# Attention scores: second products on 64 rows, in pairs, and the wide scores at another place in the period

## The chip, the cores and the metric

One core of one Trainium2 chip runs the whole program. The metric is the time of one execution in device microseconds (us). Inside the core, TensorE multiplies matrices, VectorE and ScalarE read its results out of PSUM, POOL (GpSimd) works on SBUF alone, and SP issues most of the DMAs. Each engine takes its instructions in order and waits on semaphores.

## The reference, cut to what matters

The reference is one transformer block for 2 sequences of 512 rows, width 256, in f32: a modulated layer norm, causal attention with 32 query heads and 8 key heads of 64 dimensions with rotary positions, a residual, then a mixture of eight LoRA experts. The change touches the scores:

```python
q = apply_rope(q)
k = apply_rope(k)
logits = jnp.einsum('bhqd,bhkd->bhqk', q, k) * scale
logits = jnp.where(causal, logits, jnp.finfo(dtype).min)
attn = jax.nn.softmax(logits, axis=-1)
```

With two sequences there are 64 heads (numbered m), 16 units u of four heads that share a key head, and four groups of four units that share one fetch of keys.

## The kernel before, in words

**Numbers in two halves.** f32 values are split into a high and a low f16 part, and a product is made of high by high, high by low and low by high. A head has 64 dimensions, so its queries fill all 128 rows of `qT`: the high part in rows 0 to 63, the low part in rows 64 to 127. `kT_h` holds the high part of the keys twice, once in each half of the rows, so that one product over 128 rows gives two of the three terms. `kT_l` holds the low part of the keys in rows 0 to 63 and zeros in rows 64 to 127 (a memset on POOL, line 1658), so that a second product over all 128 rows adds the third term.

**Tiles.** A head's 512 query rows make four tiles of 128. Tile qt needs (qt + 1) * 128 keys, so the products are 128, 256, 384 and 512 columns wide. `FILLS` (line 35) puts them into three fills of a PSUM bank: f = 0 is tile 3 (512 columns), f = 1 is tiles 2 and 0 (384 + 128), f = 2 is tile 1 (256). There are two banks, taken in turns: fill f of head m goes to bank (m + f) % 2. So fill 1 of head m + 1 goes to the bank of fill 2 of head m, and fill 0 of head m + 1 to that of fill 1 of head m.

**Who reads them.** VectorE's `row_max` (line 1384) reads a fill, writes the masked, scaled scores to SBUF with each row's extreme, and counts `maxed` up by one, three times per head. ScalarE takes the exponentials (line 1029), TensorE transposes them (line 574), ScalarE and VectorE make the high and low parts (lines 1036 and 1392), TensorE multiplies them with the values (lines 598 to 602), and VectorE normalises (lines 1401 and 1405).

**The order on TensorE** is written out by hand in one loop over periods n (line 670): the transposes of head n + 1, the values of head n, fill 2 of head n + 2, the period's first projection step (`project`, three products of 512 columns or six of 256), some rarer work, fill 0 of head n + 3, in even periods from 10 on an output product (`output`, twelve products of 256 columns, for n = 52 to 55 in halves), the period's other projection steps, and fill 1 of head n + 3. Periods up to n = 48 have one or two projection steps; then they run out. VectorE's order in a period (line 1422) is: row maxima of fills 0 and 1 of head n + 2, a low part, the normalising of head n, the row maximum of fill 2 of head n + 2, another low part. The normalising waits for the values of head n.

**DMAs.** Rotated queries and keys go to a buffer in HBM and come back in the layout above (`spill_item`, `fetch_item`): one DMA for a unit's queries, three for a group's keys, all in SP's order together with loads of weights and the transposing DMAs of the outputs. Heads 0 and 1 and the first key head come straight from SBUF.

Of the kernel before, what the change touches and what calls it, by code (L numbers as in the profile page):

```python
# [7 lines left out]
F32 = mybir.dt.float32  # L8
# [6 lines left out]
P = 128  # L15
B, S, D = 2, 512, 256
H, KVH, HD = 32, 8, 64
HW = HD // 2
F, E, R = 704, 8, 16
T = S // P  # L20
DK = D // P
G = H // KVH
UNITS = B * KVH
HEADS = B * H
# [29 lines left out]
LATE_AT = 54  # L54
LATE_SPLIT = LATE_AT + 3
WSLOTS = 4
CHUNK_OF = {c: i for i, c in enumerate(CHUNKS)}

SPLIT_AT = [None] * 6 + [-1, 1, 3, 5, 7, 8, 9, 11, 13, 14, 18, 20, 24, 28] + [30 + 2 * i + 2 * (i > 3) for i in range(FFN_CHUNKS)]
# [60 lines left out]
def wait(eng, sem, value):  # L120

    if value < 1:
        return
    eng.wait_ge(sem, value)
# [8 lines left out]
def block_kernel(nc, x, chunks, cos, sin, cT, wmod, gateT, out, spill, gate_rows):  # L133
    ctx = ExitStack()
    with ctx:
# [175 lines left out]
        def q_slot(u, j):  # L311
            return (u % 2) * G + j

        def rotated(eng, it):

            if it < 2:
                eng.wait_ge(rot_dve, it + 1)
            else:
                eng.wait_ge(rot_pool, it - 1)
# [22 lines left out]
        def _(sp):  # L342
# [12 lines left out]
            def fetch_item(it):  # L355

                kind, n = ITEMS[it]
                sp.wait_ge(spilled[it % 2], 16 * (it // 2 + 1))
                rows = spill[it].rearrange("(r j) s -> r j s", j=4)
                if kind == "q":  # L360
                    wait(sp, s_done, 12 * (n - 1))
                    first = 2 if it == 1 else 0
                    at = q_slot(n, 0)
                    sp.dma_start(qT[:, at + first:at + G, :], rows[:, first:]).then_inc(q_landed[n % 2], 16)
                else:
                    wait(sp, s_done, 48 * (n - 1))
                    first = 1 if it == 0 else 0
                    for at in (0, HD):
                        sp.dma_start(kT_h[at:at + HD, n % 2, first:, :], rows[0:HD, first:]).then_inc(k_landed[n % 2], 16)
                    sp.dma_start(kT_l[0:HD, n % 2, first:, :], rows[HD:P, first:]).then_inc(k_landed[n % 2], 16)  # L370

            def transpose_outputs(p):

# [42 lines left out]
            for n in range(FIRST_PERIOD, HEADS):  # L416
# [5 lines left out]
                for it in range(DIRECT, len(ITEMS)):  # L422
                    kind, m = ITEMS[it]
# [24 lines left out]
        def _(pe):  # L448
# [82 lines left out]
                if s == 1:  # L531
                    mm.then_inc(proj_done, 1)

            def scores(m, f):

                u, j = m // G, m % G
                sg, kv = u // 4, u % 4
                bank = S_BANK + (m + f) % 2
                if f == 0:
                    if m < 2:  # L540
                        pe.wait_ge(q_first[m], 64)
                    else:
                        pe.wait_ge(q_landed[u % 2], 16 * (u // 2 + 1))
                    if m == 0:
                        pe.wait_ge(k_first, 96)
                    elif m == 4 or m % 16 == 0:
                        pe.wait_ge(k_landed[sg % 2], 48 * (sg // 2 + 1))
                if m == 0 and f == 1:
                    pe.wait_ge(mod_sb, 2)
                wait(pe, maxed, 3 * m + f - 1)  # L550
                off = 0
                for qt in FILLS[f]:
                    w = (qt + 1) * P
                    c = slice(qt * P, (qt + 1) * P)
                    pe.matmul(ps[:, bank, off:off + w], qT[:, q_slot(u, j), c], kT_h[:, sg % 2, kv, 0:w],  # L555
                              start=True, stop=False)
                    mm = pe.matmul(ps[:, bank, off:off + w], qT[:, q_slot(u, j), c], kT_l[:, sg % 2, kv, 0:w],  # L557
                                   start=False, stop=True)
                    off += w
                mm.then_inc(s_done, 1)  # L560

            def transpose_probs(m):

# [106 lines left out]
            for n in range(FIRST_PERIOD, HEADS):  # L670
                if n == HEADS - 2:
                    pe.wait_ge(op_added, (n - 10) // 2)
                    output(W - 1, 2, out_bank(n))
                if 0 <= n + 1 < HEADS:
                    transpose_probs(n + 1)
                if n == HEADS - 1:
                    pe.wait_ge(fs["lg"], 1)
                    output(W - 1, 3, MISC_BANK)
                if n >= 0:
                    values(n)  # L680
                if 0 <= n + 2 < HEADS:
                    scores(n + 2, 2)
                steps = range(steps_before(n), steps_before(n + 1))
                for step in steps[:1]:
                    project(step)
                if n in XN2_AT:
                    pe.wait_ge(normed, n + 1)
                    transpose_rows(XN2_AT.index(n), PV_BANK, xn2, xnT_mm, T)
                if n == GATES_AT:
                    pe.wait_ge(normed, n + 1)  # L690
                    pe.wait_ge(g_m, 2)
                    pe.transpose(ps[0:2 * B * DK, PV_BANK, 0:P], g_abs[:, :, :, :].rearrange("p i b k -> p (i b k)"), ident[:, :])\
                      .then_inc(turned, 1)
                if n == 56:
                    pe.wait_ge(op_added, (LATE_OUT[1] - 10) // 2 + 1)
                    transpose_rows(0, 6, xn_f[:, 0:T], xnT_mm, B * T)
                    transpose_rows(1, 7, xn_f[:, 0:T], xnT_mm, B * T)
                if n == 60:
                    gate_logits(0)
                if n + 3 < HEADS:  # L700
                    scores(n + 3, 0)
                if n >= 10 and n % 2 == 0 and n < HEADS - 2:
                    if out_bank(n) == PV_BANK:
                        pe.wait_ge(normed, n + 1)
                    else:
                        pe.wait_ge(op_added, (n - 10) // 2)
                        if n == LATE_OUT[0]:
                            pe.wait_ge(raw_out, RAW_COUNT[-1])
                        if n == 58:
                            pe.wait_ge(fs["h2h"], DK)  # L710
                    output((n - 10) // 8, (n - 10) % 8 // 2, out_bank(n), range(2 if n in HALVED else 4))
                if n - 1 in HALVED:
                    output((n - 11) // 8, (n - 11) % 8 // 2, out_bank(n - 1), range(2, 4))
                for step in steps[1:]:
                    project(step)
                if n + 3 < HEADS:
                    scores(n + 3, 1)
                if n == -1:
                    modulation((10, 11), PV_BANK)

# [933 lines left out]
        def _(pool):  # L1654
            pool.memset(eps[:, :], EPS).then_inc(k_ones, 1)
            pool.memset(ident[:, :], 0.0).then_inc(k_ones, 1)
            pool.memset(causal[:, :], 0.0).then_inc(k_ones, 1)
            pool.memset(kT_l[:, :, :, :].rearrange("p a b c -> p (a b c)").bitcast(F32), 0.0).then_inc(k_ones, 1)
            pool.memset(vh[:, :, :, :, HD:HD + 1], 1.0).then_inc(k_ones, 1)
            for e in range(E):  # L1660
                pool.memset(rev[:, e:e + 1], float(E - e)).then_inc(k_ones, 1)
            n_ones = 5 + E
            pool.wait_ge(k_ones, n_ones)
            pool.affine_select(out=ident[:, :], in_=ident[:, :], compare_op=ALU.not_equal, fill=1.0, base=0,
                               pattern=[[-1, P]], channel_multiplier=1).then_inc(k_ones, 1)
# [294 lines left out]
```

## Time and profile before

| | |
|---|---|
| three runs | 451.66, 450.12, 451.03 us |
| median | 451.03 us |
| span of the profiled execution, first to last instruction | 447.9 us |
| a time for the profiled execution beside its span | not listed; the median of the runs lies 3.1 us above the span |
| mean granted TensorE clock | 0.994 |
| score products, lines 555 and 557 | 256 each, four of either in a head |

The profile is of one execution. In it a matmul's end is modelled: its duration holds a tail in which the next one already runs, so the distance between two starts is the time that a product takes in a stream. PE is TensorE, PEld its weight loads, DVE VectorE, ACT ScalarE, SPq SP's DMA issues.

### The profile page before, as it was taken

What the parts mean: (1) busy time and instruction counts of PE and PEld (TensorE: products, weight loads), DVE (VectorE), ACT (ScalarE), POOL (GpSimd) and SP (SyncE); (2) the same over time, 40 slices, a digit from 0 to 9 for tenths busy, and PEclk for the clock granted to TensorE, in tenths of its full rate; (3) what the DMA queues carried; (4) which work ended last, traced back from release to release, by engine and by line L of the source; (5) the groups of instructions that cost most, each with busy time, mean ns of one, the idle gap of its engine ahead of it and who ended that gap; (6) DMA issues with size and microseconds to landing.
All of it is one profiled execution on the core that took longest, in us unless ns stands there. A gap on an engine that the chain in (4) does not pass through costs nothing.

```text
span 447.9 us, 12339 instructions
## 1 busy us (share of the span) xinstructions
PE 427.4 (95%) x4513; PEld 308.2 (69%) x4513; DVE 359.7 (80%) x995; ACT 349.4 (78%) x643; POOL 342.2 (76%) x305
## 2 busy tenths in 40 slices
PE   8989999899999999999999999998999989999994
PEld 4557777687877888778788787886866444554563
DVE  5978798688898889888888998998866778545567
ACT  4688999889899899989989979989846456743441
POOL 5677999997699986769999896874324894486692
PEclk9999999999999999999999999999999999999999
DMA  8466426658132694334349332257110000000001
GB/s 288 153 204 200 135 60 187 141 149 211 26 119 65 186 224 140 100 71 133 95 130 212 98 95 61 84 158 129 25 25 0 1 1 2 0 1 0 25 23 49
DMA packets 57020, 44.86 MB, mean 100 GB/s; under 512 B 35768, under 2 KB 48512, under 8 KB 56960
## 3 DMA queue, kind: packets, MB, share of 16 engines
q1 hardware_dynamic: 56352, 43.41, 35.9%
q8 instruction: 37, 0.61, 0.5%
q10 hardware_dynamic: 608, 0.66, 0.4%
q14 instruction: 23, 0.19, 0.1%
HBM read 23.93 MB, written 11.54 MB: 79 GB/s over the span
## 4 chain that ended last, share of the span: by engine, by line
PE 66%; POOL 12%; DVE 7%; issue 5%; ACT 4%; DMA 3%; SPq 2%; DVEq 0%; ACTq 0%; POOLq 0%
PE ps L574 11%; PE ps L489 10%; PE ps L491 9%; PE ps L490 9%; PE ps L555 5%; PE ps L557 5%; PE ps L820 3%; PE ps L598 3%; PE ps L602 3%; PE ps L600 3%; POOL raw L1686 2%; POOL rot L1686 2%; PE ps L850 2%; POOL rot L1705 2%; POOL on_l L1710 1%
## 5 line engine op out<-in xcount | busy, mean ns | idle before, releaser
L1392 DVE SCALAR_TENSOR_TENSOR pl<-ps,ph 128x512 f16<-128x512 f32 (+1 forms) x128 | 105.1, 821 | 21.9 <-ACT ph L1036 18.5
L1029 ACT ACTIVATE prob<-prob,least 128x512 f32<-128x512 f32 (+3 forms) x256 | 122.5, 554 | 0.0
L1384 DVE CUSTOM_DVE_ANT_0 prob<-ps,causal 128x512 f32<-128x512 f32 (+3 forms) x256 | 117.4, 484 | 5.1 <-PE ps L557 3.9
L1036 ACT ACTIVATE ph<-ps 128x512 f16<-128x512 f32 (+1 forms) x128 | 86.8, 700 | 20.2 <-PE ps L574 17.9
L574 PE MATMUL ps<-ident,prob 128*128 128x128 f32 x640 | 81.8, 274 | 0.7 <-DVE pl L1392 0.6
L555 PE MATMUL ps<-kT_h,qT 128*128 128x512 f16 (+3 forms) x256 | 76.2, 300 | 3.6 <-DVE least L1384 2.7
L574 PEld LDWEIGHTS ps<-ident,prob 128*128 128x128 f32 x640 | 68.9, 141 | 1.9 <-DVE pl L1392 1.3
L557 PE MATMUL ps<-kT_l,qT 128*128 128x512 f16 (+3 forms) x256 | 69.7, 299 | 0.0
L598 PE MATMUL ps<-vh,ph 128*128 128x65 f16 x640 | 64.9, 195 | 0.4 <-DVE pl L1392 0.4
L600 PE MATMUL ps<-vl,ph 128*128 128x64 f16 x640 | 64.9, 193 | 0.0
L602 PE MATMUL ps<-vh,pl 128*128 128x65 f16 x640 | 64.8, 193 | 0.0
L598 PEld LDWEIGHTS ps<-vh,ph 128*128 128x128 f16 x640 | 59.1, 97 | 0.7 <-DVE pl L1392 0.7
L600 PEld LDWEIGHTS ps<-vl,ph 128*128 128x128 f16 x640 | 58.7, 99 | 0.7
L602 PEld LDWEIGHTS ps<-vh,pl 128*128 128x128 f16 x640 | 58.8, 98 | 0.0
L1710 POOL TENSOR_TENSOR on_l<-on,on_h 128x512 f16<-128x512 f32 x31 | 36.1, 1164 | 26.1 <-ACT on_h L1043 26.1
L489 PE MATMUL ps<-hT_h,w_h 128*128 128x512 f16 x128 | 48.5, 379 | 0.3 <-DVE tm L1518 0.2
L491 PE MATMUL ps<-hT_h,w_l 128*128 128x512 f16 x128 | 48.5, 379 | 0.0
L490 PE MATMUL ps<-hT_l,w_h 128*128 128x512 f16 x128 | 48.5, 379 | 0.0
L1675 POOL TENSOR_TENSOR w_l<-wst,w_h 128x512 f16<-128x512 f32 x30 | 35.0, 1169 | 13.4 <-ACT w_h L993 11.0
L1705 POOL TENSOR_TENSOR rot<-rot 128x1024 f16<-128x1024 f32 x18 | 38.5, 2141 | 4.1 <-ACT rot L1008 4.1
L1686 POOL TENSOR_TENSOR raw<-raw,sin_sb 128x1024 f32<-128x1024 f32 x17 | 40.4, 2375 | 0.0
L1762 POOL TENSOR_TENSOR av_l<-av,av_h 128x512 f16<-128x512 f32 x20 | 27.7, 1388 | 16.6 <-ACT av_h L1169 16.5
(224 smaller groups left out, 998.7 us busy)
## 6 DMA issues: line engine op xcount, KB each, us to landing
spill<-rot SPq DMA_DIRECT2D x20, 512.0 KB, 3.2
wst<-chunks SPq DMA_DIRECT2D x30, 256.0 KB, 4.2
qT<-spill SPq DMA_DIRECT2D x15, 512.0 KB, 3.6
kT_h<-spill SPq DMA_DIRECT2D x6, 256.0 KB, 3.8
xs<-x SPq DMA_DIRECT2D x2, 512.0 KB, 5.7
oT<-wmod SPq DMA_DIRECT2D x2, 512.0 KB, 8.8
raw<-chunks SPq DMA_DIRECT2D x4, 256.0 KB, 4.8
out<-xs SPq DMA_DIRECT2D x4, 256.0 KB, 2.1
```

Source lines behind the costliest of these rows:

```text
L489: pe.matmul(o, lh, rh, start=first, stop=False)
L490: pe.matmul(o, lh, rl, start=False, stop=False)
L491: return pe.matmul(o, ll, rh, start=False, stop=last)
L555: pe.matmul(ps[:, bank, off:off + w], qT[:, q_slot(u, j), c], kT_h[:, sg % 2, kv, 0:w], start=True, stop=False)
L557: mm = pe.matmul(ps[:, bank, off:off + w], qT[:, q_slot(u, j), c], kT_l[:, sg % 2, kv, 0:w], start=False, stop=True)
L574: mm = pe.transpose(ps[:, PT_BANK + c // 512, c % 512:c % 512 + P], prob[:, m % 2, c:c + P], ident[:, :])
L598: pe.matmul(ps[:, PV_BANK, at:at + HD + 1], ph[:, m % 2, c:c + P], vh[:, sg % 2, kt, kv, :], start=first, stop=False)
L600: pe.matmul(ps[:, PV_BANK, at:at + HD], ph[:, m % 2, c:c + P], vl[:, sg % 2, kt, kv, :], start=False, stop=False)
L602: mm = pe.matmul(ps[:, PV_BANK, at:at + HD + 1], pl[:, m % 2, c:c + P], vh[:, sg % 2, kt, kv, :], start=False, stop=last)
L1029: act.activation(prob[:, m % 2, c], prob[:, m % 2, c], ACT.Exp, bias=least[:, m % 2, qt:qt + 1], scale=-1.0).then_inc(exp_done, 1)
L1384: ins = dve.tensor_tensor_reduce(prob[:, m % 2, at:at + w], ps[:, bank, off:off + w], causal[:, S - w:S], -1.0 / HD ** 0.5, 3.0e38, ALU.ad ...
L1392: dve.scalar_tensor_tensor(out=pl[:, m % 2, c], in0=ps[:, PT_BANK:PT_BANK + 3, :].rearrange("p a b -> p (a b)")[:, c], scalar=PROB_SCALE, ...
```

## The change

The second product of every tile now reads 64 rows of `qT` and `kT_l` in place of 128. For tiles 2, 0 and 1 these are rows 0 to 63. From unit 1 on (`SWAPPED = 1`), the queries of tile 3 are fetched with their halves swapped, high part in rows 64 to 127, and the low keys are fetched into both halves of `kT_l`; so tile 3's second product reads rows 64 to 127. Unit 0 keeps the old layout.

Fills 0 and 1 of a head become one function, `scores_wide`, that first waits for the row maxima of all earlier heads (`maxed` 3m) and then makes the first products of tiles 3, 2 and 0 and after them the second ones, tile 3's directly ahead of those of tiles 2 and 0. It stands where fill 0 stood, behind the period's first projection step; nothing of the scores is left at the period's end. Fill 2, `scores_narrow`, keeps its place. In a fill of two tiles only the first product opens the bank's accumulation.

A unit's queries take three DMAs in place of one (unit 0 excepted), a group's keys four in place of three, and the memset of `kT_l` goes.

```diff
+SWAPPED = 1
...
-                    sp.dma_start(qT[:, at + first:at + G, :], rows[:, first:]).then_inc(q_landed[n % 2], 16)
+                    if n < SWAPPED:
+                        sp.dma_start(qT[:, at + first:at + G, :], rows[:, first:]).then_inc(q_landed[n % 2], 16)
+                    else:
+                        sp.dma_start(qT[:, at:at + G, 0:3 * P], rows[:, :, 0:3 * P]).then_inc(q_landed[n % 2], 16)
+                        sp.dma_start(qT[0:HD, at:at + G, 3 * P:S], rows[HD:P, :, 3 * P:S]).then_inc(q_landed[n % 2], 16)
+                        sp.dma_start(qT[HD:P, at:at + G, 3 * P:S], rows[0:HD, :, 3 * P:S]).then_inc(q_landed[n % 2], 16)
...
-                    sp.dma_start(kT_l[0:HD, n % 2, first:, :], rows[HD:P, first:]).then_inc(k_landed[n % 2], 16)
+                        sp.dma_start(kT_l[at:at + HD, n % 2, first:, :], rows[HD:P, first:]).then_inc(k_landed[n % 2], 16)
...
+            def score_tiles(m, f):
...
+                for qt in FILLS[f]:
+                    w = (qt + 1) * P
+                    yield (ps[:, S_BANK + (m + f) % 2, off:off + w], (q_slot(u, j), slice(qt * P, (qt + 1) * P)),
+                           (u // 4 % 2, u % 4, slice(0, w)))
                     off += w
+            def scores_high(m, f):
+                for i, (o, q, k) in enumerate(score_tiles(m, f)):
+                    pe.matmul(o, qT[:, q[0], q[1]], kT_h[:, k[0], k[1], k[2]], start=(i == 0), stop=False, skip_group_check=True)
+            def scores_low(m, f, half):
+                for o, q, k in score_tiles(m, f):
+                    mm = pe.matmul(o, qT[half, q[0], q[1]], kT_l[half, k[0], k[1], k[2]], start=False, stop=True,
+                                   skip_group_check=True)
                 mm.then_inc(s_done, 1)
+            def scores_wide(m):
...
+                wait(pe, maxed, 3 * m)
+                scores_high(m, 0)
+                if u < SWAPPED:
+                    scores_low(m, 0, slice(0, HD))
+                    scores_high(m, 1)
+                else:
+                    scores_high(m, 1)
+                    scores_low(m, 0, slice(HD, P))
+                scores_low(m, 1, slice(0, HD))
+            def scores_narrow(m):
+                wait(pe, maxed, 3 * m + 1)
+                scores_high(m, 2)
+                scores_low(m, 2, slice(0, HD))
...
                 if 0 <= n + 2 < HEADS:
-                    scores(n + 2, 2)
+                    scores_narrow(n + 2)
...
                 if n + 3 < HEADS:
-                    scores(n + 3, 0)
+                    scores_wide(n + 3)
...
                 for step in steps[1:]:
                     project(step)
-                if n + 3 < HEADS:
-                    scores(n + 3, 1)
...
-            pool.memset(kT_l[:, :, :, :].rearrange("p a b c -> p (a b c)").bitcast(F32), 0.0).then_inc(k_ones, 1)
```

## Rows read from the trace of the kernel before

**Rows 1.** The page, busy time, share of the span and instructions by engine.

```profile
PE 427.4 (95%) x4513; PEld 308.2 (69%) x4513; DVE 359.7 (80%) x995; ACT 349.4 (78%) x643; POOL 342.2 (76%) x305
```

**Rows 2.** The page, the chain that ended last, share by engine.

```profile
PE 66%; POOL 12%; DVE 7%; issue 5%; ACT 4%; DMA 3%; SPq 2%; DVEq 0%; ACTq 0%; POOLq 0%
```

**Rows 3.** Stretches: start:end, length, busy us (instructions) by engine, clock, DMA share, GB/s.

```profile
46.00:88.00 42.00, 37.96 (x477) 28.80 (x474) 34.29 (x107) 39.81 (x76) 41.32 (x29) 1.00 0.49 127
88.00:272.00 184.00, 183.97 (x2309) 147.18 (x2308) 162.34 (x503) 165.60 (x309) 158.88 (x114) 1.00 0.49 127
272.00:322.00 50.00, 46.85 (x675) 39.41 (x674) 45.41 (x147) 46.65 (x88) 33.76 (x37) 1.00 0.42 102
```

**Rows 4.** Timeline of period 35: start us, duration us, engine, line, operation, [idle before].

```profile
203.53 0.19 PE L602 MATMUL ps<-vh,pl 128*128 128x65 f16 x1
203.56 0.27 PE L555 MATMUL ps<-kT_h,qT 128*128 128x256 f16 x1
203.76 0.18 DVE L1401 RECIPROCAL rsum<-ps 128x4 f32<-128x4 f32 x1 [0.24 <-PE ps L602]
203.77 0.38 PE L489 MATMUL ps<-hT_h,w_h 128*128 128x512 f16 x1
204.32 0.42 DVE L1384 CUSTOM_DVE_ANT_0 prob<-ps,causal 128x256 f32<-128x256 f32 x1
204.42 0.38 PE L555 MATMUL ps<-kT_h,qT 128*128 128x512 f16 x1
204.64 0.38 PE L557 MATMUL ps<-kT_l,qT 128*128 128x512 f16 x1
204.66 0.08 DVE L1384 DVE_READ_ACCUMULATOR2_ANT least<- 128x1 f32 x1
205.50 0.33 PE L555 MATMUL ps<-kT_h,qT 128*128 128x384 f16 x1
205.66 0.33 PE L557 MATMUL ps<-kT_l,qT 128*128 128x384 f16 x1
205.88 0.22 PE L557 MATMUL ps<-kT_l,qT 128*128 128x128 f16 x1
205.94 1.26 PE L574 MATMUL ps<-ident,prob 128*128 128x128 f32 x10
```

**Rows 5.** Timeline, a wait of tiles 2 and 0 in period 2.

```profile
48.36 0.08 DVE L1384 DVE_READ_ACCUMULATOR2_ANT least<- 128x1 f32 x1
48.50 0.34 PE L555 MATMUL ps<-kT_h,qT 128*128 128x384 f16 x1 [0.68 <-DVE least L1384]
```

**Rows 6.** Timeline, the product with 8 columns of weights and its follower.

```profile
138.19 0.27 PE L692 MATMUL ps<-ident,g_abs 128*8 128x128 f32 x1
138.30 0.38 PE L555 MATMUL ps<-kT_h,qT 128*128 128x512 f16 x1
```

**Rows 7.** Timeline of period 52, with half an output between the scores.

```profile
283.32 0.38 PE L555 MATMUL ps<-kT_h,qT 128*128 128x512 f16 x1
284.20 0.08 DVE L1384 DVE_READ_ACCUMULATOR2_ANT least<- 128x1 f32 x1
284.84 1.26 PE L574 MATMUL ps<-ident,prob 128*128 128x128 f32 x10
```

**Rows 8.** Timeline, TensorE ahead of the output of period 10.

```profile
86.12 0.28 PE L489 MATMUL ps<-w_h,oT 128*128 128x256 f16 x1 [2.18 <-DVE on L1405]
```

**Rows 9.** Timeline, the fetch of the last unit's queries and their first use.

```profile
298.08 0.51 SPq L364 DMA_DIRECT2D qT<-spill  x1
303.81 0.38 PE L555 MATMUL ps<-kT_h,qT 128*128 128x512 f16 x1
```

**Rows 10.** The view of tile qT, DMAs from issue to landing.

```profile
DMA to landing us min/median/max: 1.7/3.5/5.0
```

**Rows 11.** Timeline of the start, POOL's last constant and TensorE's first transposes.

```profile
4.35 0.10 POOL L1671 MEMSET rsum<- 128x4 f32 x1
9.50 1.32 PE L480 MATMUL ps<-ident,prob 128*128 128x128 f32 x8
```

More of the change, by code:

```diff
@@ L312, in q_slot, with q_count @@
             return (u % 2) * G + j
+        def q_count(u):
+            return 16 * sum(1 if v < SWAPPED else 3 for v in range(u % 2, u + 1, 2))
         def rotated(eng, it):
@@ L532, in project @@
                     mm.then_inc(proj_done, 1)
-            def scores(m, f):
+            def score_tiles(m, f):
                 u, j = m // G, m % G
[L537 to L550, printed above, removed]
                 off = 0
@@ L553, in scores @@
                     w = (qt + 1) * P
[L554 to L558, printed above, removed]
-                    off += w
-                mm.then_inc(s_done, 1)
+                    yield (ps[:, S_BANK + (m + f) % 2, off:off + w], (q_slot(u, j), slice(qt * P, (qt + 1) * P)),
+                           (u // 4 % 2, u % 4, slice(0, w)))
+                    off += w
+            def scores_high(m, f):
[5 more added lines that the diff above has]
+                                   skip_group_check=True)
+                mm.then_inc(s_done, 1)
+            def scores_wide(m):
+                u = m // G
+                sg = u // 4
+                if m < 2:
+                    pe.wait_ge(q_first[m], 64)
+                else:
+                    pe.wait_ge(q_landed[u % 2], q_count(u))
+                if m == 0:
+                    pe.wait_ge(k_first, 96)
+                    pe.wait_ge(mod_sb, 2)
+                elif m == 4 or m % 16 == 0:
+                    pe.wait_ge(k_landed[sg % 2], 64 * (sg // 2 + 1))
+                wait(pe, maxed, 3 * m)
[3 more added lines that the diff above has]
+                    scores_high(m, 1)
+                else:
+                    scores_high(m, 1)
[5 more added lines that the diff above has]
+                scores_low(m, 2, slice(0, HD))
             def transpose_probs(m):
@@ L1661, in _ @@
                 pool.memset(rev[:, e:e + 1], float(E - e)).then_inc(k_ones, 1)
-            n_ones = 5 + E
+            n_ones = 4 + E
             pool.wait_ge(k_ones, n_ones)
```

## The prediction

> **What bounds the kernel now.** I read the page's shares first: TensorE is busy 95% of the span, VectorE 80%, ScalarE 78% [rows 1]. Busy shares of a pipelined engine say little, so next comes the chain of waits, of which TensorE holds 66% [rows 2]. The table by stretch says where: from 88 to 272 us TensorE has no idle time at all at full granted clock, while VectorE is busy for 162 of 184 us; from 46 to 88 and from 272 to 322 us it idles 4.0 and 3.2 us [rows 3]. So between 88 and 272 us whatever shortens TensorE's list of work shortens the kernel, and whatever makes it wait lengthens it.
>
> Then the timeline of one period, n = 35 [rows 4]. TensorE starts a product when the columns of the one before have gone in, at 2.4 GHz: three products of 512 columns take 0.65 us (0.216 each), 384 columns 0.16, 128 columns 0.055 (0.06 as rounded). Its order is: last value product (203.53), head 37's narrow scores (203.56 to 203.77), the first projection step (203.77 to 204.42), tile 3's scores of head 38 (204.42 to 204.85), one more step, the scores of tiles 2 and 0 (205.50 to 205.94). Beside it VectorE: it has been idle when the values end, then takes the reciprocal (203.76), the normalising product and the row maximum of the narrow scores (204.32), whose last part ends at 204.66 + 0.08 = 204.74. That maximum frees the bank into which tiles 2 and 0 go next. Now their scores start at 205.50, long after it, and nobody waits.
>
> **The wait.** The new scores_wide waits for `maxed` 3m ahead of tile 3's products as well, and it stands where tile 3's scores stood. TensorE comes there at 204.42 and the maximum ends at 204.74. Where such a wait was real, the product started 0.06 us after the maximum's end (48.36 + 0.08 = 48.44, then 48.50) [rows 5]. So TensorE stands for 204.74 + 0.06 - 204.42 = 0.38 us, and its whole in-order list behind it: output products, the second step, the next head's transposes and values. VectorE cannot come earlier: its three operations start from the end of the value products, which stays where it is in front of the wait. Going through all heads, in 30 of the 39 periods n = 10 to 48 (n = 35 is one of them) the maximum ends 0.31 or 0.32 us after tile 3's scores begin; in 7 it is 0.62 to 0.88 (VectorE was late from the period before, which a slower TensorE lets it make up, so I count 0.32), in one 0.17, in one 3.06. Wait: 39 x 0.38 = +14.8 us.
>
> **The pair.** From head 4 on, tile 3's second product (512 columns, rows 64 to 127) stands next to those of tiles 2 and 0 (384 + 128 columns, rows 0 to 63). If the halves of the array run side by side, one of the two 0.216 us disappears: 39 x 0.216 = -8.4 us. The narrow second product has no partner and saves nothing.
>
> **Changing between 128 and 64 rows.** Each head does it four times, twice in the narrow and twice in the wide scores; no row of before shows a 64-row product. The nearest is the one product with another array shape, 8 columns of weights: the next one starts 138.30 - 138.19 = 0.11 us later [rows 6], what a 128-column f32 transpose takes in a stream, (1.26 - 0.17) / 10 = 0.11 us [rows 4]. So the lower end is 0. The upper end is an array that must run empty first: a 512-column product is shown 0.38 us long where the next starts after 0.216 [rows 4], a tail of 0.163 us. A gain is excluded, since a change of shape does no work. That one row changes columns, not rows, so I take a third of the way, 0.055 us. The two of the narrow scores lie ahead of the wait: 0.11, and even 0.33, is less than the 0.38 that TensorE stands there anyway, and they cost nothing. The two of the wide scores are paid: 39 x 0.11 = +4.3 us.
>
> The Trainium skill, page "TensorEngine Tiling (Array Packing)", section "Tiling Modes" (Key Properties), says that a change of tiling mode, as against a change of tile, drains TensorE. By that rule the upper end would hold for each of the paid changes; the row with 8 columns does not show a drain, but its shape may not be such a change.
>
> **The light periods.** From n = 49 on a period has one projection step or none in front of the wait. In n = 52 to 55 half an output (6 products, 0.65 us) lies between the two scores and covers VectorE's time: tile 3's scores start at 283.32, the maximum ends at 284.28, tiles 2 and 0 follow and are through at 284.84 [rows 7]. After: wait until 284.28 + 0.06, then 0.65 of wide scores (0.216 + 0.16 + 0.055 + 0.216), then the half output, 0.65: end 285.64, +0.80 each, 4 x 0.80 = 3.2 us. The other eight of n = 49 to 60 already waited there, or at the output; the same reckoning gives between -0.05 and +0.5, about 1.5 us together. With the changes of shape, 12 x 0.11 = 1.3: +6.0 us.
>
> **The early periods,** n = 0 to 9. TensorE stands there already for 4.0 us, most of it in one place, 2.18 us ahead of an output at 86.12 [rows 8], and POOL is busy 41.3 of 42 us [rows 3]. Added waits of 10 x 0.16 us, and the wide scores of heads 0 to 3 without a partner, fall into that. I take 0, with bounds of -1 and +3.
>
> **Moved and added DMAs.** A unit's queries come in three DMAs in place of one, a group's keys in four in place of three, in SP's order. The tightest query fetch is issued at 298.08 and needed at 303.81, 5.7 us; such fetches land in 1.7 to 5.0 us, median 3.5 [rows 9, 10]. Two more issues of about 0.5 us fit with the median. I take 0; with the worst landing 1.5 us too late in each of three tight units (1, 14, 15): up to +4. The memset that goes stands in front of work on POOL that is done at 4.35 + 0.10 us, and TensorE's first transpose, which waits for that, starts at 9.50 [rows 11]: 0.
>
> **Sum** against this execution's span: 14.8 - 8.4 + 4.3 + 6.0 + 0 = +16.7 us, 447.9 to 464.6. The page gives no total beside the span; the median of the runs, 451.03, stands 3.1 above it, and I carry that over: 467.7, rounded 468.
>
> **Rivals.**
> *The array runs empty at every change:* 0.163 in place of 0.055, two paid changes in 51 periods, +11 us: 479. For it: a product's shown tail; against it the 8-column row [rows 6].
>
> *The halves do not run side by side,* so the change does not do what it says: 0.216 us more in 51 periods, +11. If the array then does not change shape either, the 5.6 us of changes go: 473; if it does, 479. For it: in every row of before a product starts when the last column of the one before has gone in. Against: different rows have nothing in common. I take 474.
>
> The Trainium skill, "TensorE: Matmul & The Clock Gate", Part 3 (Packing small matmuls), gives 3.07 times the speed for four row tiles at N = 512. By my estimate from it two would gain 1.54 times, 0.28 us for the pair in place of 0.216, and the sum would be 471.
>
> *Queries land late* at units 1, 14 and 15: 468 + 4 = 472. Against: every period in front of them grows too.
>
> *Not slower:* the 64-row products slip in beside the full products in front of them too. Then the wide scores take 0.43 us (0.216 + 0.16 + 0.055) where they took 0.86, -0.43 against +0.38, no change of shape is paid, and 39 periods give -2 us. It decides once the second products cost under 0.05 us a head. The waits of n = 0 to 9 would give back 2 to 3 us, the light periods cost 2.4: 449. For it: head 37's first narrow product starts 0.03 us after a value product that is shown 0.19 long [rows 4], so TensorE does overlap its products. Against: a full product holds all rows, and no product in the trace starts before the columns of the one before are in.
>
> **Chances.** Forecast 45% (its own range 461 to 474: changes from 0 to 0.11 us, early periods -1 to +3); running empty 15%; no pairing 20%; late queries 10%; not slower 10%, of which faster by over 0.3% (about 1.4 us, what a measurement here can tell) 6% and within it 4%. Slower by over 0.3%: 90%. The range 458 to 484 leaves out the last rival and the worst of the second with the third together.
>
> **What would show it.** In a period like n = 35: TensorE idle ahead of tile 3's first product, released by VectorE's row maximum, by about 0.2 us as the profile counts it (0.38 less the 0.163 tail), in nearly every period. Second products 64 rows deep; tile 2's starting within some 0.02 us of tile 3's shows the pair, 0.216 later refutes it. The start after a 64-row product, less its columns, is the price of a change. The period of n = 52 longer by 0.8 to 1.0 us. If tile 3's scores start without a wait, or the period between 88 and 272 us is shorter than now, the prediction is wrong at its first step.

## The result, and the profile after

The changed kernel takes 484.65 us (median of 4 runs, 483.64 to 485.79), the kernel before 450.57 beside it (449.83 to 451.66): 1.074 times as long, interval 1.069 to 1.079. The forecast was 468 us, its range 458 to 484. The direction is right; the rise is 34 us where 17 were forecast, and the time lies 0.65 us above the range. The profiled execution of after took 484.07 us, its span is 482.3 us. A ratio below is always to the kernel before in runs on the same chip, its 95% interval in brackets.

The page of after, shares and the chain by engine:

```profile
PE 448.7 (93%) x4513; PEld 297.1 (62%) x4513; DVE 362.0 (75%) x995; ACT 350.3 (73%) x643; POOL 340.5 (71%) x304
PE 71%; DVE 10%; issue 9%; ACT 8%; DMA 1%; ACTq 0%; DVEq 0%
```

VectorE and ScalarE do the same work as before [rows 1]. TensorE is busy 21 us longer with the same number of instructions, and in the chain VectorE's share rises from 7 to 10% and ScalarE's from 4 to 8% [rows 2]. The three stretches of [rows 3] in after (columns as there):

```profile
46.00:88.00 42.00, 39.16 (x471) 26.09 (x470) 33.97 (x108) 38.75 (x73) 36.98 (x25) 1.00 0.46 112
88.00:272.00 184.00, 177.50 (x2081) 124.63 (x2080) 144.90 (x446) 150.34 (x281) 147.41 (x107) 1.00 0.50 127
272.00:322.00 50.00, 45.14 (x561) 32.72 (x561) 41.49 (x132) 40.83 (x77) 37.65 (x39) 1.00 0.32 81
```

Between 88 and 272 us TensorE gets through 2081 matmuls where it did 2309, at the same full clock, and now it idles, 6.5 us; VectorE idles 39 us where it idled 22. Both wait for each other. The busy figure hides nearly half of TensorE's stops: a matmul's modelled tail covers the first 0.16 us of each, and the distances between starts make the stops ahead of tile 3's scores 11.5 us in that stretch.

Period 35 of after (start us, duration, engine, line, operation, idle before), against [rows 4]:

```profile
223.68 0.19 PE L635 MATMUL ps<-vh,pl 128*128 128x65 f16 x1
223.71 0.27 PE L557 MATMUL ps<-kT_h,qT 128*128 128x256 f16 x1
223.91 0.28 PE L562 MATMUL ps<-kT_l,qT 64*128 64x256 f16 x1
223.91 0.18 DVE L1432 RECIPROCAL rsum<-ps 128x4 f32<-128x4 f32 x1 [0.24 <-PE ps L635]
224.12 0.39 PE L499 MATMUL ps<-hT_h,w_h 128*128 128x512 f16 x1
224.57 0.38 PE L501 MATMUL ps<-hT_h,w_l 128*128 128x512 f16 x1
224.81 0.08 DVE L1415 DVE_READ_ACCUMULATOR2_ANT least<- 128x1 f32 x1
225.04 0.59 PE L557 MATMUL ps<-kT_h,qT 128*128 128x512 f16 x3
225.56 0.39 PE L562 MATMUL ps<-kT_l,qT 64*128 64x512 f16 x3
225.89 0.39 PE L499 MATMUL ps<-hT_h,w_h 128*128 128x512 f16 x1
226.14 0.69 DVE L1415 CUSTOM_DVE_ANT_0 prob<-ps,causal 128x512 f32<-128x512 f32 x1 [0.38 <-PE ps L562]
226.55 1.26 PE L607 MATMUL ps<-ident,prob 128*128 128x128 f32 x10
```

**The wait.** The values' last product starts at 223.68, the narrow row maximum ends at 224.81 + 0.08 = 224.89, 1.21 us later, as before (204.74 - 203.53). Tile 3's first product starts at 225.04, 1.36 after the values; before it was 204.42 - 203.53 = 0.89. So every such period is 0.47 longer ahead of the wide scores. The first projection step ends its columns at 224.57 + 0.22 = 224.79: TensorE stands 0.25 us there, yet no idle is shown, as the tail of L501 runs to 224.95 and leaves only 0.09. A gap in the starts is to be read here, not the idle column.

**The changes.** From the narrow first product to its second are 0.20 us; 256 columns took 0.10 to 0.11 before. From that to the projection step 0.21 again. In the wide scores the three high products hold 1024 columns, 0.43 us, and the 64-row ones follow 0.52 after the first: +0.09.

**The pair.** All three 64-row products stand within 0.39 us, the shown length of a single one of 512 columns: tile 3's runs beside the two others. Tile 2's starts within 0.01 us of tile 3's in all 35 periods between 88 and 272 us. But the step behind them starts 0.33 us after them instead of 0.22: the change back, +0.11. The wide scores take 225.89 - 225.04 = 0.85 us; before, in two places, 204.85 - 204.42 plus 205.94 - 205.50 = 0.87.

Summed over the trace (distances between starts):

| part of the time | forecast | measured |
|---|---|---|
| last value product to tile 3's scores, n = 10 to 48 | +14.8 | +21.6 |
| pair and changes, n = 10 to 48 (from tile 3's scores to the transposes; without the stop at the output of period 10) | -4.1 | -0.4 |
| transposes and values, n = 10 to 48 | 0 | -0.5 |
| light periods, n = 49 to 60 | +6.0 | +8.2 |
| early periods, n = 0 to 9: +4.4, less 2.4 as the stop at the output of period 10 [rows 8] goes | 0 | +2.0 |
| start, up to the values of head 0 | 0 | +4.4 |
| behind period 60 | 0 | -0.9 |
| sum | +16.7 | +34.4 |

Every fourth period from 16 on is longer still. In period 36 ScalarE has a rotation's copy and an output's copy ahead of the high parts that VectorE needs. The first line is of before, the same copy there; the others are of after:

```profile
205.70 0.60 ACT L1023 ACTIVATE raw<-ps 128x512 f32<-128x512 f32 x1 [0.24 <-PE ps L491]
226.75 0.60 ACT L1054 ACTIVATE raw<-ps 128x512 f32<-128x512 f32 x1 [1.13 <-PE ps L501]
227.24 0.62 ACT L1074 ACTIVATE on_h<-on 128x512 f16<-128x512 f32 x1
227.76 1.29 ACT L1067 ACTIVATE ph<-ps 128x512 f16<-128x512 f32 x2
228.38 0.69 DVE L1423 SCALAR_TENSOR_TENSOR pl<-ps,ph 128x512 f16<-128x512 f32 x1 [0.85 <-ACT ph L1067]
229.88 0.08 DVE L1415 DVE_READ_ACCUMULATOR2_ANT least<- 128x1 f32 x1
230.11 0.59 PE L557 MATMUL ps<-kT_h,qT 128*128 128x512 f16 x3 [0.32 <-DVE least L1415]
```

The rotation's copy waits for the second projection step, which now stands behind the wait and behind the scores of tiles 2 and 0: the copy starts 226.75 - 223.68 = 3.07 us after the values of period 35, where before it was 205.70 - 203.53 = 2.17. ScalarE stands 1.13 us for it instead of 0.24, and the output's copy behind it starts 3.56 or 3.57 us after the values in all nine such periods. The low part starts at 228.38 and holds back the normalising behind it on VectorE; the row maximum ends 1.44 us after the values (228.52) instead of 1.21, and TensorE starts the wide scores 1.59 after them. In 11 of the 39 periods the maximum comes later than at 1.21: these are n = 16, 20 and so on to 48, and 10 and 12.

### The profile page after: what moved, and what is told of

Read it like the earlier page. It is cut to its first block, busy times and chain, and to the rows that moved or that the text cites. A ratio compares the mean times of both kernels' runs of the same rounds, so it can differ in the third digit from the quotient of the medians.

```text
span 482.3 us, 12372 instructions
## 1 busy us (share of the span) xinstructions
PE 448.7 (93%) x4513; PEld 297.1 (62%) x4513; DVE 362.0 (75%) x995; ACT 350.3 (73%) x643; POOL 340.5 (71%) x304
## 4 chain that ended last, share of the span: by engine, by line
PE 71%; DVE 10%; issue 9%; ACT 8%; DMA 1%; ACTq 0%; DVEq 0%
PE ps L499 12%; PE ps L607 10%; PE ps L501 10%; PE ps L500 10%; PE ps L557 8%; PE ps L562 6%; ACT ph L1067 3%; PE ps L631 2%; PE ps L635 2%; PE ps L633 2%; PE ps L851 2%; DVE prob L1415 2%; ACT on_h L1074 2%; PE ps L881 2%; DVE pl L1423 2%
## 5 line engine op out<-in xcount | busy, mean ns | idle before, releaser
L607 PEld LDWEIGHTS ps<-ident,prob 128*128 128x128 f32 x640 | 73.0, 143 | 6.5 <-DVE pl L1423 1.8
L557 PE MATMUL ps<-kT_h,qT 128*128 128x512 f16 (+3 forms) x256 | 56.2, 298 | 20.0 <-DVE least L1415 16.7
L557 PEld LDWEIGHTS ps<-kT_h,qT 128*128 128x128 f16 x256 | 20.6, 96 | 51.5 <-issue 43.7
L501 PE MATMUL ps<-hT_h,w_l 128*128 128x512 f16 x128 | 48.5, 379 | 0.0
L1705 POOL TENSOR_TENSOR w_l<-wst,w_h 128x512 f16<-128x512 f32 x30 | 34.9, 1167 | 17.9 <-ACT w_h L1024 15.8
L562 PE MATMUL ps<-kT_l,qT 64*128 64x512 f16 (+3 forms) x256 | 44.5, 304 | 0.0
```

The source lines that it names most:

```text
L501: return pe.matmul(o, ll, rh, start=False, stop=last)
L557: pe.matmul(o, qT[:, q[0], q[1]], kT_h[:, k[0], k[1], k[2]], start=(i == 0), stop=False, skip_group_check=True)
L607: mm = pe.transpose(ps[:, PT_BANK + c // 512, c % 512:c % 512 + P], prob[:, m % 2, c:c + P], ident[:, :])
```

## Experiments

**What a change between 128 and 64 rows costs.** Two kernels change this alone in the kernel before: no order, no wait, no DMA. Rows 64 to 127 of the low keys are zeros there, so the result is the same. The first does the narrow second product on 64 rows, two changes a head, ahead of no wait:

```diff
+                    r = slice(0, HD) if f == 2 else slice(0, P)
-                    mm = pe.matmul(..., qT[:, q_slot(u, j), c], kT_l[:, sg % 2, kv, 0:w],
+                    mm = pe.matmul(..., qT[r, q_slot(u, j), c], kT_l[r, sg % 2, kv, 0:w],
```

> The kernel before with one edit: the narrow second product (tile 1) reads 64 rows in place of 128, order and waits as before. Theory: each change between 128 and 64 rows costs TensorE about 0.1 us wherever it stands, so two per head, 0.19 us in 60 heads where TensorE has no idle time, less a little in the early and light periods: 461 us (459 to 463). Rival: the gaps of 0.1 us around the 64-row products of the changed kernel are only seen because TensorE waits there anyway and cost nothing in a full list: 451 us (450 to 452).

Measured 458.76 us, 1.015 [1.010, 1.020], a little under the range on record. The periods n = 10 to 48, from the last value product of head 10 to that of head 49, take 194.86 us instead of 187.46: 7.40 / 39 / 2 = 0.095 us a change. So a change is not free.

The second does all four second products so, eight changes a head (`r = slice(0, HD)` in every fill):

> The kernel before with all four second products of a head on 64 rows, unpaired, order and waits as before: eight changes per head. Theory, 0.1 us per change: 4 times the loss of the run with two, 490 us (484 to 496). Rival, TensorE runs empty for the whole tail of 0.163 us at each change: 8 x 0.163 x 60 = 78 us, 529 us. Rival, changes are free: 451 us.

Measured 495.27 us, 1.097 [1.091, 1.103]; periods 10 to 48 take 31.33 longer: 31.33 / 39 / 8 = 0.100 us. A row of it where nobody waits, tile 3's scores between a step and an output (TensorE's timeline):

```profile
215.20 0.38 PE L491 MATMUL ps<-hT_h,w_l 128*128 128x512 f16 x1
215.41 0.38 PE L555 MATMUL ps<-kT_h,qT 128*128 128x512 f16 x1
215.72 0.39 PE L558 MATMUL ps<-kT_l,qT 64*128 64x512 f16 x1
216.04 0.28 PE L489 MATMUL ps<-w_h,oT 128*128 128x256 f16 x1
```

0.21 from the step to the scores, both on 128 rows; then 0.31 into 64 rows and 0.32 out of them. The price, 0.10 us, is less than the whole tail of 0.163.

The Trainium skill's page "TensorEngine Tiling (Array Packing)", section "Tiling Modes", says that a change of tiling mode drains TensorE. The trace agrees in that each change costs.

**The wait alone.** The changed kernel with the scores of before: 128 rows, one DMA for a unit's queries, the memset, but the wide scores in one place behind one wait.

Against the kernel before:

```diff
-                wait(pe, maxed, 3 * m + f - 1)
+                if f != 1:
+                    wait(pe, maxed, 3 * m + (f == 2))
...
                     scores(n + 3, 0)
+                    scores(n + 3, 1)
...
-                if n + 3 < HEADS:
-                    scores(n + 3, 1)
```

> The kernel before with all products on 128 rows, but the scores of tiles 3, 2 and 0 in one place behind the first projection step and behind one wait for the row maximum, as in the changed kernel. No change of rows, no pair. Theory: TensorE starts tile 3 0.15 us after the row maximum's end, so 1.36 us after the last value product in place of 0.90, +0.46 us in the 39 middle periods, 2 us where VectorE is late, 8 us in the light periods: 480 us (476 to 484), about the changed kernel's 484. Rival, the terms on record: a start 0.06 us after the maximum, 0.38 us in 39 periods and 7 us in the light ones: 473 us. Rival, the loss of the changed kernel is the changes of rows and not the wait: below 460 us.

Measured 481.0 us, 1.064 [1.058, 1.070]. Its periods 10 to 48 take 205.83 us, after's 205.75: the place and the wait make the whole loss there, and the 64-row products neither gain nor cost. Its start is shorter: the last value product of head 0 stands at 39.49 us in it, at 42.66 in after and at 38.21 before. More of the wait can be seen here, as the narrow scores end earlier; TensorE's products of 512 columns (count, busy us, mean ns, idle ahead and its releasers):

```profile
L556 PE MATMUL ps<-kT_h,qT 128*128 128x512 f16 x64 | 24.1, 376 | 32.2 <-DVE least L1384 30.7 <-DMA qT<-rot 1.4
```

30.7 us of idle time ahead of tile 3's products are put down to the row maximum (line 1384); in the kernel before these products did not wait for that of the narrow scores.

**The pair.** The changed kernel with the queries of every unit in the old layout, so that all second products read rows 0 to 63; order, waits and changes stay, a unit's queries come in one DMA.

```diff
-SWAPPED = 1
+SWAPPED = UNITS
...
                 scores_high(m, 0)
-                if u < SWAPPED:
-                    scores_low(m, 0, slice(0, HD))
-                    scores_high(m, 1)
-                else:
-                    scores_high(m, 1)
-                    scores_low(m, 0, slice(HD, P))
+                scores_high(m, 1)
+                scores_low(m, 0, slice(0, HD))
                 scores_low(m, 1, slice(0, HD))
```

> The changed kernel with all second products on rows 0 to 63, tile 3's too, in the same order and with the same number of changes of rows; queries unswapped in one DMA per unit. So the pair cannot run side by side. Theory: the pair saves 0.216 us in 60 heads, so this is 13 us slower than the changed kernel: 497 us (494 to 500). Rival: the starts side by side in the trace are only issues and the pair saves nothing: 484 us (482 to 486).

Measured 495.26 us, 1.097 [1.090, 1.104]. Its wide scores in a period:

```profile
233.54 0.59 PE L557 MATMUL ps<-kT_h,qT 128*128 128x512 f16 x3
234.06 0.60 PE L562 MATMUL ps<-kT_l,qT 64*128 64x512 f16 x3
234.60 0.39 PE L499 MATMUL ps<-hT_h,w_h 128*128 128x512 f16 x1
```

The second products take 234.60 - 234.06 = 0.54 us where the pair takes 0.33; periods 10 to 48 are 8.12 longer than after's, 8.12 / 39 = 0.208. The halves do run side by side, nearly in full (0.216 forecast). Of the 0.54, 0.43 are the 1024 columns, so three 64-row products in a row pay one change, about 0.11, and not one each: it is the change that costs, not the 64-row product.

**The restart.** Before tile 3's scores TensorE waits on two semaphores, the queries' and `maxed`. In after they start 0.15 us behind the maximum in all 39 periods; the forecast took 0.06 from [rows 5], a start with one. So the wait for the queries is done once a unit:

```diff
-                else:
+                elif m == 2 or m % G == 0:
                     pe.wait_ge(q_landed[u % 2], q_count(u))
```

> The changed kernel, with the wait for a unit's queries only at the unit's first head (and at head 2), not at each head. So three heads in four wait for one semaphore in front of tile 3, as tiles 2 and 0 did in the kernel before, and not for two. Theory: the second wait is what makes the start 0.15 us late after the row maximum where it was 0.06; start 0.06 us after it in three periods of four, -0.09 x 0.75 x 58 = -4 us: 480.5 us (479 to 482). Rival: the 0.09 us is the weight load, which cannot run ahead of the wait: 484.5 us (483 to 486), and 0.15 us everywhere.

Measured 481.94 us, 1.070 [1.064, 1.077]. Period 35 of it:

```profile
221.35 0.08 DVE L1415 DVE_READ_ACCUMULATOR2_ANT least<- 128x1 f32 x1
221.49 0.61 PE L557 MATMUL ps<-kT_h,qT 128*128 128x512 f16 x3
```

0.06 in 30 periods, 0.15 in the 9 whose head opens a unit and so still waits on both. The second wait, its condition long true, costs 0.09 us each time; periods 10 to 48 are 2.26 shorter than after's. The rival on record, 0.15 everywhere, falls.

**Changes ahead of the wait.** The narrow second product back on 128 rows from head 4 on (the low keys are in both halves there, so a fourth term, low by low, is added).

```diff
-                scores_low(m, 2, slice(0, HD))
+                scores_low(m, 2, slice(0, HD) if m < 4 else slice(0, P))
```

> The changed kernel with the narrow second product on 128 rows from head 4 on (it then adds the low part of the queries by the low part of the keys as well, a fourth term). Two changes of rows less per head, both in front of the wait. Theory: they lie in the time that TensorE stands at the wait, which gets 0.19 us longer instead: 484 us (482.5 to 485.5). Rival: each change costs its 0.1 us wherever it stands: 52 x 0.19 = -10 us, 474 us.

Measured 485.19 us, 1.076 [1.071, 1.081]; periods 10 to 48 take 205.77 us, after's 205.75. The narrow changes are hidden, as forecast.

**Can the wait be shortened?** If the row maximum is what TensorE stands for, VectorE can do it ahead of the normalising:

```diff
-                if n >= 0:
-                    norm(n)
                 if 0 <= n + 2 < HEADS:
                     row_max(n + 2, 2)
+                if n >= 0:
+                    norm(n)
```

> The changed kernel with two of VectorE's operations in the other order: the row maximum of the narrow scores ahead of the normalising of the head that has just got its values. TensorE's order is untouched. Theory: the wait is for VectorE's chain behind the values; without the normalising in front the maximum ends about when TensorE arrives, 1.1 us after the last value product in place of 1.36 in the 39 middle periods, and in the light ones 0.2 us earlier: 484.5 - 10 - 2.5 = 472 us (467 to 475). Rival: the normalising, now 0.4 us later, holds up something else by as much (the next values wait for it): 484 us or more.

Measured 478.52 us, 1.063 [1.058, 1.068]. The size was wrong: periods 10 to 48 take 201.49 us, 4.26 less than after's: the lateness of every fourth period is gone, but in the others the maximum ends 1.14 us after the values where it ended 1.21, 0.07 us each. It is bound by the narrow scores themselves now. In period 35 of this kernel the last value product starts at 219.33 and VectorE waits for the narrow second product:

```profile
219.56 0.28 PE L562 MATMUL ps<-kT_l,qT 64*128 64x256 f16 x1
220.03 0.42 DVE L1415 CUSTOM_DVE_ANT_0 prob<-ps,causal 128x256 f32<-128x256 f32 x1 [0.71 <-PE ps L562]
220.38 0.08 DVE L1415 DVE_READ_ACCUMULATOR2_ANT least<- 128x1 f32 x1
```

The product starts 0.23 after the values, VectorE 0.47 after the product, and the maximum ends 0.43 later.

The same, with the edits of the two kernels ahead of it (narrow on 128 rows, queries once a unit):

> The run with VectorE's row maximum first, and both single edits with it: narrow second product on 128 rows, queries waited for once per unit. Theory: nothing is left in front of tile 3 but 0.05 to 0.1 us of wait, and behind it the pair and its two changes cancel: middle periods 0.07 us over the kernel before, 3 us, light and early periods 7 us: 461 us (457 to 465). Rival: as the pair and its changes cancel, so does the rest, 451 us; or the wait only moves to another place, above 470 us.

Measured 472.21 us, 1.047 [1.042, 1.053]. This misses the range on record too. Without the change ahead of the narrow second product the maximum ends 1.03 after the values, and tile 3's scores mostly start 0.06 later, at 1.09, not at before's 0.89. The theories on record had tile 3 start 1.1 us after the values in the one kernel and wait 0.05 to 0.1 us in the other; the chain from the narrow second product to the end of its maximum, 0.47 + 0.43 us in the rows above, and the restart behind it leave no room for that. None of these edits hides the wait in this place.

**Another place.** The wide scores at the period's end, where tiles 2 and 0 stood and where the maximum is long done (`scores_wide(n + 3)` moved behind the last projection step):

> The changed kernel with its wide scores (pair and all) moved to the end of the period, where tiles 2 and 0 stood before. There the row maximum is long done and TensorE should not wait in the middle periods. Theory: the wait goes, the wide scores cost the same as before (the pair saves 0.21, its two changes of rows take 0.20), and the two changes of the narrow scores, no longer hidden, cost 0.19 in 39 periods: +7.4, light periods +1, start and early periods +2 to +4: 462 us (457 to 466). Rival: tile 3's scores now come 0.6 us and more later to VectorE, which is busy 162 of 184 us, and it becomes the bound: above 470 us.

Measured 474.55 us, 1.051 [1.041, 1.062]; periods 10 to 48: 201.50. The range on record is missed, and the time is that of the rival, a late VectorE. The same with narrow on 128 rows and the queries once a unit:

> The same with the narrow second product on 128 rows from head 4 on and the queries waited for once per unit. Theory: pair against two changes is all that is left in the middle periods, so they take what they took before, 187.5 us from the values of head 10 to those of head 49; with 2 to 4 us in the start and the early periods 454 us (451 to 458). Rival: VectorE's later start shows: above 462 us. If the pair is worth more than its changes here, below 450 us, and faster than the kernel before.

Measured 465.18 us, 1.030 [1.023, 1.037]; periods 10 to 48: 196.21. Here too the rival's time came and not the theory's. The odd periods mostly take 4.42 us (before 4.39), the even ones, which hold an output, 5.41 and more (before 5.05). Why, from period 36 of this kernel:

```profile
219.18 1.31 PE L607 MATMUL ps<-ident,prob 128*128 128x128 f32 x10
219.44 0.69 DVE L1415 CUSTOM_DVE_ANT_0 prob<-ps,causal 128x512 f32<-128x512 f32 x1 [1.27 <-PE ps L562]
220.05 0.42 DVE L1451 TENSOR_TENSOR acc<-ps,acc 128x256 f32<-128x256 f32 x1
220.62 0.19 PE L631 MATMUL ps<-vh,ph 128*128 128x65 f16 x1
```

VectorE adds up the output (line 1451) in its order behind tile 3's row maximum. That maximum has to wait 1.27 us for scores that now come at the period's end; the addition ends at 220.47, and only then is the bank free into which the values go (their wait for `op_added`): they start 1.44 us after the transposes, where before it was 1.10. The wait has moved on, from TensorE's scores to its values.

So the last kernel once more, with the wide scores of the even periods between the two halves of the output (elsewhere they stay at the period's end):

```diff
+                    parts = (range(2),) if n in HALVED else (range(2), range(2, 4))
+                    for part in parts:
+                        if part.start == 2 and n + 3 < HEADS:
+                            scores_wide(n + 3)
+                        output((n - 10) // 8, (n - 10) % 8 // 2, out_bank(n), part)
```

> The run with the pair at the period's end and the narrow product on 128 rows, with one more edit: in periods with a whole output, the wide scores stand between its two halves and not behind it. So TensorE comes there about 1.55 us after the last value product, later than the row maximum (1.27), and VectorE gets tile 3's scores 0.65 us earlier than at the end. Theory: neither the wait nor VectorE's late start is left in the middle periods, and the pair and its two changes of rows cancel: 188 us from the values of head 10 to those of head 49 (187.5 in the kernel before, 196 in the run at the end), 456 us in all (452 to 460). Rival: VectorE is late all the same, 194 us and more, 462 us and more. If the pair were worth more than its two changes, below 185 us.

Measured 459.75 us, 1.021 [1.016, 1.025]; periods 10 to 48: 190.33, the even ones mostly 5.09, the odd ones 4.42.

Last the same place, order and waits with the scores of before on 128 rows, no pair and no change of shape:

> The kernel before, all on 128 rows and without a pair, with its scores of tiles 3, 2 and 0 in the place of the run k_pair_mid, behind one wait for the row maximum. Theory: the same middle stretch as k_pair_mid within 1.5 us (the pair against its changes is worth nothing), 455 us in all (451 to 459). Rival: the pair is worth its 0.2 us a head where nobody waits, and this is 6 us and more slower than k_pair_mid.

Measured 457.15 us, 1.013 [1.008, 1.019]; periods 10 to 48: 191.62. The pair with its two changes is worth 1.29 us over 39 heads, 0.03 us each, near the difference of 0.208 and 2 x 0.10. In all this kernel is still 2.6 us shorter than the one with the pair, as the last value product of head 0 stands at 38.66 us in it and at 42.59 in the other. None of the twelve beats the kernel before.

## Why the prediction was right or wrong

- **TensorE waits for the narrow row maximum in nearly every period: right,** and it is the main term. The kernel with 128-row products and this wait alone is 1.064 times as long as before. The sign given for it, some 0.2 us of idle time in the profile, showed only 0.09 in after: the two changes of the narrow scores, 0.2 us, fill a part of the stand.
- **0.38 us a period: too small, +21.6 instead of +14.8.** Two parts of that term were mis-sized. The restart of 0.06 was read from a start with one semaphore to wait for; with the queries' semaphore ahead it is 0.15, and with the queries waited for once a unit it was 0.06 again: the 28 plain periods lose 0.46 to 0.47, not 0.38. And late periods were put at nothing. Of the seven of before whose maximum came 0.62 to 0.88 after tile 3's start (n = 12, 13, 14, 18, 26, 34, 42), six did make up their lag, as the prediction said. But in after 11 periods are late, 9 of them by 0.23 and two by 0.7 and 0.9. The nine are new: their second projection step comes 0.90 us later after the values, by the 0.47 of the wait and the 0.43 of the scores of tiles 2 and 0 that moved ahead of it, and ScalarE, which needs that step for its next copy, hands the lag on to VectorE. The kernel on 128 rows with this wait has the same nine. The row maximum ahead of the normalising takes this regular lag away. Of the 6.8 us by which the term was too small, the lateness makes 3.7 and the restart the rest: 39 periods at the plain 0.46 would be 17.9.
- **The pair, -0.216 a head: right** (-0.208). In after the pair took 0.33 us less the change of 0.11, so 0.22. The estimate of 0.28 us, worked out from the 3.07 times for four row tiles in the Trainium skill, "TensorE: Matmul & The Clock Gate", Part 3 (Packing small matmuls), was too long.
- **A change of shape at 0.055: mis-sized.** It is 0.095 to 0.100 us, between the bounds of 0 and 0.163. The nearest row, the 8-column product [rows 6], shows no extra time and drew the choice down; it changes the columns of the array and not the rows, and was a poor stand-in. With two paid changes a head the pair's -4.1 us became -0.4.
- **The narrow changes cost nothing behind the wait: right.** Put back on 128 rows they change nothing (205.77 against 205.75), though alone in the kernel before they cost 7.4 us.
- **Light periods +6.0: +8.2.** Period 52, forecast 0.80 and 0.11 for the changes longer, is 4.85 us instead of 3.75, +1.10. The maximum ends at the same 1.21 after the values; the restart (+0.09) and the dearer changes (+0.09) make the rest.
- **Early periods 0, bounds -1 to +3: +2.0.** The stop of 2.2 us at the output of period 10 did take in part of the waits. The other waits were not swallowed: five of the ten periods lose 0.46 or 0.47, three more.
- **Start, costed at nothing: wrong, +4.4, and not settled.** TensorE's timeline of after:

```profile
7.65 1.95 PE L475 MATMUL ps<-c_s,oT 128*128 128x2 f32 x16 [0.59 <-DMA oT<-wmod]
11.80 1.86 PE L659 MATMUL ps<-hT_h,w_h 128*128 128x512 f16 x4
29.28 0.38 PE L557 MATMUL ps<-kT_h,qT 128*128 128x512 f16 x1 [0.36 <-DVE modT L1339]
```

  Of +2.2 us until the first scores, 0.36 is the wait for the modulation's copy, which now stands ahead of tile 3 of head 0 (the other kernels with that wait ahead of tile 3 start them 0.4 to 0.6 later than before). Most of the rest is a stretch at half the clock, behind 0.59 us in which TensorE stood for the modulation's weights: four products take 1.86 us at 11.80, where the same took 1.18 before. The experiments' kernels do not have it there, and the stop alone does not bring it: with the row maximum first TensorE stood 0.67 us in the same place, and those four products took 1.19. The other 2.2 lie between 28 and 44 us, again with a lower clock (below). Over the profiled executions of all kernels the last value product of head 0 goes with the granted clock between 28 and 44 us: it stands at 38.2 to 39.7 us in the five at 1.00, at 40.5 to 42.7 in the four at 0.89, at 42.0 to 42.8 in the three at 0.79, and at 43.8 and 43.9 in the two at 0.64 and 0.68. One of the five at 1.00 has all the added DMAs (the wide scores at the period's end, narrow ones on 128 rows: 39.67), and one of the two lowest has a single query DMA a unit (the kernel without the pair, 43.84). So the added query DMAs are not the main part; what lowers the clock stays open.
- **The rivals.** "Late queries" was refuted by the wait view, which shows no wait of the middle periods for them. "The array runs empty" had the right sign but too high a price, 0.163 us a change where 0.10 was measured. "No pairing" fell with the unpaired kernel. "Not slower" would have needed second products under 0.05 us a head; those of the wide scores take 0.33 and 0.09 for the change ahead of them.

## What to carry to other kernels

When two pieces of work with waits of their own are joined behind one wait, price the join by the latest releaser: the time at which it ends, counted from the event that starts its chain, plus the restart as that waiter will have it, with every semaphore that stands ahead of it; then look which readers (here the row maxima, an output's addition, and ScalarE's copy of a projection step) take their order from the moved work. Two products on halves of the array save one product's columns and pay a change into and out of that shape: at 0.10 us a change 512 columns (0.216 us) only break even here, unless the changes lie ahead of a wait. A stop shorter than a matmul's modelled tail shows no idle time; read distances between starts.

## What the runs showed of the hardware that was not expected

Where TensorE waits for two semaphores in a row, and the first is long there, its start behind the second still came 0.09 us later than with the second wait alone (0.15 against 0.06).

Two products on different halves of the rows started within 0.01 us of each other; on the same half the second came 0.23 later, about the time of the first one's 512 columns. A change between 128 and 64 rows cost 0.095 to 0.100 us.

TensorE's granted clock at the start, between 28 and 44 us, was 1.00 in the kernel before and in the three of the experiments whose wide second products read 128 rows, and 0.64 to 0.89 in nine of the ten kernels, after included, where they read 64 (the exception, the wide scores at the period's end with narrow ones on 128 rows, had 1.00). TensorE idles in that stretch in all of them. In after, two stretches of the start (columns as in [rows 3]):

```profile
8.00:16.00 8.00, 7.88 (x38) 4.23 (x38) 5.94 (x19) 4.54 (x9) 3.91 (x4) 0.79 0.96 346
36.00:44.00 8.00, 7.14 (x59) 4.98 (x60) 4.47 (x17) 5.44 (x12) 7.78 (x6) 0.79 0.61 177
```

The clock has two levels, so a mean of 0.79 is a part of the stretch at 1.2 GHz: TensorE gets through 59 matmuls between 36 and 44 us, where it did 98 in the kernel before. From 46 us on the clock is full again. These are readings of one execution each; over five executions of the kernel without the pair the mean clock of the whole run lay between 0.978 and 0.993. That the 64-row products bring the low clock between 28 and 44 us about is only suggested by this. The one between 8 and 16 us lies ahead of the first score product (29.28) and can't come from them.
